# Gathers written out with row numbers from the record table, and register loads of six and eight numbers at once

## What was changed

The gathers are no longer in a loop: all 834 stand one after the other in GpSimd's program. Each takes its row numbers straight from a column of `table`, waits by itself for the product that last read its buffer, and neither the copy to `from8` nor the `pace` addition is left. VectorE loads the bucket numbers of a turn in one register load of six, ahead of the turn's first addition. In the expert stage TensorE and VectorE load eight expert numbers once per eight tiles, and hold them; TensorE loads one number by itself for the second products of each eighth tile. The loops there start at a multiple of eight, so that seven more tiles stand before each loop.

```diff
-                def gather(t, s):
-                    e.wait_ge(f_emm.sem, f_emm.freed(t))
-                    e.wait_ge(f_from.sem, f_from.after(t))
-                    e.wait_ge(f_pace.sem, f_pace.after(t - 1))
-                    e.tensor_tensor(pace[:, 1:2], zeros[:, 0:1], zeros[:, 1:2], ALU.add).then_inc(f_pace.sem, 1)
+                for t in range(turns):
                     for j in range(GRP):
-                        e.indirect_dma_start(gathered[s][j][:, :], None, y_d,
-                                             bass.IndirectOffsetOnAxis(from8[s][:, j:j + 1], 0))\
-                            .then_inc(g_in[j].sems[s], 16)
-
-                def tile(m):
-                    for k in range(STEPS):
-                        gather(m * STEPS + k, k % 2)
-
-                woven(e, tile)
-                for t in range(FUSED * STEPS, turns):
-                    gather(t, t % 2)
+                        if t >= 2:
+                            e.wait_ge(f_emm.sem, f_emm.after(t - 2, j + 1))
+                        e.indirect_dma_start(gathered[t % 2][j][:, :], None, y_d,
+                                             bass.IndirectOffsetOnAxis(table[:, GRP * t + j, 0:1], 0))\
+                            .then_inc(g_in[j].sems[t % 2], 16)
...
-                def indices(t, s):
-                    e.wait_ge(f_emm.sem, f_emm.freed(t))
-                    e.tensor_copy(from8[s][:, :], table[:, bass.ds(GRP * t, GRP), 0]).then_inc(f_from.sem, 1)
-
-                def add(t, j):
-                    b = e.value_load(bucket_of_tile[0:1, bass.ds(GRP * t + j, 1)], min_val=0, max_val=TILES - 1)
+                def buckets(t):
+                    _, values = nc.values_load_multi_w_load_instructions(
+                        bucket_of_tile[0:1, bass.ds(GRP * t, GRP)], engines=[mybir.EngineType.DVE], min_val=0,
+                        max_val=TILES - 1,
+                        skip_runtime_bounds_check_because="bucket_of_tile is a count of ends, cut at TILES - 1")
+                    return values
+
+                def add(t, j, b):
...
                     if ahead:
                         hot(t + 1, 1 - s)
+                    values = buckets(t)
                     for j in range(GRP):
-                        add(t, j)
+                        add(t, j, values[j])
...
-                    if ahead and not (isinstance(t, int) and t + 2 >= turns):
-                        indices(t + 2, s)
...
+        def round_of_experts(engine, t):
+            _, values = nc.values_load_multi_w_load_instructions(
+                expert_of_tile[0:1, bass.ds(t, ROUND)], engines=[engine], min_val=0, max_val=EXPERTS - 1,
...
                 def first_products(t, s):
-                    n = expert(e, t)
+                    if s == 0:
+                        held[:] = round_of_experts(mybir.EngineType.PE, t)
+                    n = held[s]
...
                 def second_products(t, s):
-                    n = expert(e, t)
+                    n = expert(e, t) if s == ROUND - 1 else held[s]
...
                 def bias(t, s):
-                    n = expert(e, t)
+                    if s == 0:
+                        held[:] = round_of_experts(mybir.EngineType.DVE, t)
+                    n = held[s]
...
                 def sum_rows(t, s):
-                    n = expert(e, t)
+                    n = held[s]
...
-                           first=first, period=ROUND)
+                           first=first, period=ROUND, peel=ROUND - 1)
```

More of the change, by code:

```diff
@@ L1506, in gps_layer_kernel @@
         row_f = Ds.sb("row_f", [P, ETILES])
-        from8 = Ds.two("from8", [P, GRP], I32)
         gathered = [[Ds.sb(f"gathered{s}_{j}", [P, D]) for j in range(GRP)] for s in range(2)]
@@ L1530, in gps_layer_kernel @@
         s_rowf = sem("s_rowf")
-        f_from = flow("f_from")
-        f_pace = flow("f_pace")
         g_in = [transfers(f"g_in{j}_", credit=0) for j in range(GRP)]
@@ L1544, in gps_layer_kernel @@
         f_pf, f_sum, f_xm = flow("f_pf5"), flow("f_sum5"), flow("f_xm5")
-        flows = [f_from, f_pace, *g_in, f_hot, f_emm, f_add, x_in, xn_in, qs_in, xm_out, f_qs, f_tq, f_qh, f_ql, f_po,
+        flows = [*g_in, f_hot, f_emm, f_add, x_in, xn_in, qs_in, xm_out, f_qs, f_tq, f_qh, f_ql, f_po,
                  f_xnb, f_y, f_st, f_mv, f_dev, f_rs, f_u, f_tu, f_uh, f_ul, f_ph, f_hb, f_hg, f_th, f_hh, f_hl,
@@ L1815, in tile @@
                     turn(m * STEPS + 6, 0, lambda: mixed(m), lambda: low_q(m + 1))
-                indices(0, 0)
-                indices(1, 1)
                 hot(0, 0)
@@ L2321, in expert @@
             return e.value_load(expert_of_tile[0:1, bass.ds(t, 1)], min_val=0, max_val=EXPERTS - 1)
+        def round_of_experts(engine, t):
+            _, values = nc.values_load_multi_w_load_instructions(
+                expert_of_tile[0:1, bass.ds(t, ROUND)], engines=[engine], min_val=0, max_val=EXPERTS - 1,
+                skip_runtime_bounds_check_because="expert_of_tile is a count of ends, cut at EXPERTS - 1")
+            return values
         with nc.Block() as block:
@@ L2374, in _ @@
             def _(e):
+                held = []
                 def first_products(t, s):
-                    n = expert(e, t)
+                    if s == 0:
+                        held[:] = round_of_experts(mybir.EngineType.PE, t)
+                    n = held[s]
                     e.wait_ge(f_hb.sem, f_hb.freed(t))
```

## What the kernel has to compute

```python
xn = _layernorm(x)
agg = jax.ops.segment_sum(xn[dst], src, num_segments=6250)   # row = src, col = dst
gnn = relu(xn @ self_w.T + self_b + agg @ neigh_w.T + neigh_b)
mix = flow_attention_and_mlp(xn)             # heads of 64, hidden layer of 256
x = x + gnn + mix
xf = _layernorm(x)
probs = softmax(xf @ Wr + br)
vals, idx = top_k(probs, 2)
cw = (one_hot(idx, 8) * vals[..., None]).sum(axis=1)
for e in range(8):                           # experts of 512 -> 256 -> 512
    h = relu(xf @ W1[e] + b1[e])
    out += cw[:, e, None] * (h @ W2[e] + b2[e])
return x + out
```

## The kernel as it stood

| | before |
|---|---|
| median of three runs (lowest, highest) | 3326.57 us (3321.1, 3329.28) |
| profiled execution, its span | 3322.64 us, 3320.1 us |
| TensorE busy | 2809.4 us (85%) |
| VectorE busy | 2262.2 us (68%) |
| GpSimd busy | 2177.2 us (66%) |
| ScalarE busy | 682.4 us (21%) |
| stage of the edge sum, first gather's start to last add's | 1468.6 to 2599.4 us |
| stage of the experts, first to last product of the first layer | 2845.8 to 3308.3 us |

### Its profile

The page is one execution under the profiler, slowest core; times in us unless marked ns, Lnnn a source line. Parts: engine busy times, 40 slices in busy tenths (PEclk is TensorE's granted clock), DMA queues, the critical chain, the costliest instruction groups (busy, mean ns, idle before and its releaser), DMA issues. The chain is left out here.

```text
span 3320.1 us, 49498 instructions
## 1 busy us (share of the span) xinstructions
PE 2809.4 (85%) x11444; PEld 1850.7 (56%) x11445; DVE 2262.2 (68%) x3685; ACT 682.4 (21%) x1191; POOL 2177.2 (66%) x2636
## 2 busy tenths in 40 slices
PE   4869999989978938968888888888888696799898
PEld 1438888745566727744334333433433594577687
DVE  9945555466577527857777777777777798566566
ACT  1013333211111103311010010101001362233233
POOL 0047777688888877757777777777777443565565
PEclk9979999999989969989999999999999656899999
DMA  2414444365656453447777677767777883576554
GB/s 102 132 51 154 150 151 153 129 231 180 233 194 236 164 203 122 131 140 224 214 221 219 210 222 218 221 212 220 218 214 201 226 287 96 189 258 224 169 194 146
DMA packets 283792, 619.17 MB, mean 186 GB/s; under 512 B 57670, under 2 KB 62799, under 8 KB 283624
## 3 DMA queue, kind: packets, MB, share of 16 engines
q0 software_dynamic: 120416, 316.67, 31.8%
q1 hardware_dynamic: 135656, 249.51, 22.1%
q10 hardware_dynamic: 27552, 51.39, 4.3%
HBM read 461.65 MB, written 161.39 MB: 188 GB/s over the span
## 5 line engine op out<-in xcount | busy, mean ns | idle before, releaser
L212 POOL DMA_INDIRECT rec_d<-rec,to x782 | 884.1, 1131 | 229.5 <-issue 226.6
L1607 POOL DMA_INDIRECT gathered<-y_d,from x834 | 795.5, 954 | 234.0 <-issue 212.4
L1628 PE MATMUL PA<-gathered,onehot 128*128 128x512 f32 x1668 | 822.4, 626 | 81.7 <-DMA gathered<-y_d,from 72.8
L1723 DVE TENSOR_TENSOR agg<-agg,PA 128x512 f32 x834 | 572.3, 686 | 217.7 <-PE PA L1628 118.2
L1628 PEld LDWEIGHTS PA<-gathered,onehot 128*128 128x128 f32 x1668 | 299.6, 196 | 513.9 <-issue 270.2
L1710 DVE TENSOR_TENSOR onehot<-PC,row_f 128x768 f32<-128x768 f32 x139 | 132.3, 952 | 72.3 <-PE PA L1628 72.3
L2448 DVE TENSOR_TENSOR ZLm<-PTZm,ZHm 128x512 fp32r<-128x512 f32 x112 | 77.5, 692 | 151.7 <-ACT ZHm L2426 151.7
L206 POOL COPY to<-place_i 128x17 int32 (+3 forms) x72 | 17.8, 247 | 197.1 <-DVE place_i L607 172.0
L2381 PE MATMUL PHm<-e_hi,ZHm 128*128 x448 | 137.8, 308 | 5.2 <-DVE ZLm L2448 4.2
L2345 POOL DMA_INDIRECT ZX<-zx_d,from_m x112 | 109.9, 981 | 28.2 <-issue 19.5
L2381 PE MATMUL PHm<-e_hi,ZLm 128*128 x448 | 126.3, 282 | 0.0
(11 more groups left out here) (451 smaller groups left out, 6633.8 us busy)
## 6 DMA issues: line engine op xcount, KB each, us to landing
Qc<-q_d SPq DMA_DIRECT2D x14, 1792.0 KB, 10.8
Kc<-k_d SPq DMA_DIRECT2D x14, 1792.0 KB, 10.6
gathered<-y_d,from POOLq DMA_INDIRECT x834, 3.7
xn_d<-XN SPq DMA_DIRECT2D x49, 256.0 KB
q_d<-Q SPq DMA_DIRECT2D x49, 256.0 KB, 2.0
k_d<-K SPq DMA_DIRECT2D x49, 256.0 KB
v_d<-V SPq DMA_DIRECT2D x49, 256.0 KB, 2.0
XNc<-xn_d ACTq DMA_DIRECT2D x49, 256.0 KB
```

The lines of the kernel that those rows point to most:

```text
L212: e.indirect_dma_start(dest, bass.IndirectOffsetOnAxis(to[s][0:rows, j:j + 1], 0), rec[s][0:rows, 2 * j:2 * j + 2], None).then_inc(scat.se ...
L1607: e.indirect_dma_start(gathered[s][j][:, :], None, y_d, bass.IndirectOffsetOnAxis(from8[s][:, j:j + 1], 0))\
L1628: e.matmul(PA[j][:, :], onehot[s][:, j, :], gathered[s][j][:, :], start=True, stop=True)\
L1723: e.tensor_tensor(rows, rows, PA[j][:, :], ALU.add).then_inc(f_add.sem, 1)
```

## A guess before measuring

The prediction took GpSimd to pace the edge sum, with VectorE close to binding after the change. From 3326.6 us it took 55 for the edge sum and 10 for the expert stage: 3261 us, from 3228 to 3300.

## On the chip

Faster: a run takes 2.5% less time than it did.

The changed kernel takes 3241.8 us in the median (3239.76 to 3247.74), against 3325.1 us for the kernel before: a ratio of 0.9753 (95% interval 0.9742 to 0.9765), or 83 us less. The prediction was 3261 us, between 3228 and 3300.

What follows compares the result with a forecast made beforehand.

Steps and rivals of the forecast that it cites:

- the stall for the jump back: Edge sum: VectorE's idle time ahead of the one-hot matrices, 72.3 us, about 3.3 us per pass, is its loop's jump back.
- its 72 us in VectorE's load after the change: Edge sum: the loop's 72 us stay and count in the 1056 us that VectorE needs after the change.
- 90 us of additions and waits: Edge sum: `pace` additions and the waits ahead of them take 90 us of GpSimd's queue, which the change removes.
- the 1046 us: Edge sum: GpSimd's need after the change, 795.5 us of gathers plus 834 gaps of 0.30 us, 74 us less.
- the feared widening to 0.45 us: Edge sum: waits ahead of every gather widen the 0.30 us gap; GpSimd needs 1171 us, kernel about 3368; slower: chance 0.08.
- 1065 us for an edge sum limited by GpSimd and VectorE together: Edge sum: GpSimd at 1046 us and VectorE at 1056 us, nearly the same load, give about 1065 us, 55 saved.
- 10 us were credited: Expert stage: of 13.3 us idle ahead of the operation that follows a register load on VectorE, 10 us are saved.
- TensorE's loads were held to be hidden: Expert stage: TensorE's register loads hide behind the round between ScalarE and VectorE; no saving is counted for them.

## Afterwards

### Why the time was right and the reason wrong

**The main cause.** VectorE's loop in the edge sum was 307 instructions long, and at each of its jumps back VectorE stood still for about 3.4 us (72.3 us in 21 times) while a packet of the instruction queue brought code; GpSimd's next gathers wait for VectorE's copy of their row numbers, and so stood still with it. Loading six bucket numbers at once shortened the loop and removed the stall. With that part alone the edge sum fell from 1131.5 to 1077.0 us and the kernel from 3320.6 (in the runs beside it) to 3263.2 us; with the whole change the edge sum takes 1079.4 us.

**That it is the loop's length, and not the loads.** With six numbers per load in every second turn only, 241 instructions, the stall was gone (1.6 us) and the whole gain there (1078.0 us, 3262.5 us), though half of the single loads remained. The trace of the kernel before says the same by itself. GpSimd's small addition opens each turn of six gathers, and the one that waits for the copy that the jump delayed is the only one to come late:

```profile
2101.51 0.20 POOL L1605 TENSOR_TENSOR pace<-zeros 128x1 f32<-128x1 f32 x1
2109.09 0.20 POOL L1605 TENSOR_TENSOR pace<-zeros 128x1 f32<-128x1 f32 x1
2119.47 0.19 POOL L1605 TENSOR_TENSOR pace<-zeros 128x1 f32<-128x1 f32 x1 [2.80 <-DVE from L1716]
2127.03 0.20 POOL L1605 TENSOR_TENSOR pace<-zeros 128x1 f32<-128x1 f32 x1
```

Here the turns take 7.58, 10.38 and 7.56 us. Over the whole loop one turn of each pass takes 10.1 us in the median and the other five 7.6 to 7.8, with all their single loads, which is the pace of the changed kernel. With two node tiles per pass, 319 instructions, the stall came back in the changed kernel (36.5 us in 10 times). The instruction queue moved 141, 146 and 90 packets where the loop had 307, 294 and 319 instructions, and 34, 35 and 39 where it had 175, 241 and 162: 4.6 to 4.9 packets for each pass of a long loop. In every kernel that stalled, packets of this queue started within the stalls, one in each with 307 and with 319 instructions and one to three with 294, and within no jump of the short loops. The traces show the stall, at 3.4 to 4.6 us a jump on average, in the loops of 294, 307 and 319 instructions, and not in those of 162, 175 and 241.

**The step that failed.** The prediction took the stall for the jump back, and saw that it delayed GpSimd through the copy; both were right. But it held that the stall would stay, counting its 72 us in VectorE's load after the change, and gave the gain to the gathers written out, which were to free GpSimd of 90 us of additions and waits. With the gathers alone written out the stall was there, 97.0 us of it, the edge sum took 1126.1 us, 5 less than before, and GpSimd waited for products instead of for the copy. It overlooked that six numbers per load take 22 instructions per turn out of the loop, 132 per pass, and that with 175 left in place of 307 its code is no longer fetched at each jump.

**What written-out gathers were worth.** The addition on GpSimd, 28 us of busy time, was to go; but it stood in the gap of 0.30 us that is there between two gathers anyway. Six gathers with the addition took 7.59 us, six without it 7.58 us, since a written-out gather, which reads its row numbers from the wide table, took 960 ns in the median in place of 946 (whether for the table or for standing outside a loop was not tried). So GpSimd's need was not the 1046 us that the prediction added up from the old gathers and their gaps: 834 gathers took 1062 us from the first start to the last end, with hardly any wait but the gap of 0.30 us, so the feared widening to 0.45 us did not come. With both kinds of register loads changed and the gathers left in their loop, the edge sum took 1078.7 us against 1079.4.

**Why the sum came out.** The prediction put 1065 us for an edge sum limited by GpSimd and VectorE together, 55 us less; measured were 52.1 less. That is partly luck. GpSimd's need was put 16 us too low, at 1046 in place of 1062 us; the prediction came to 1065 only because it added 19 us for a VectorE held up by the very stall that went away. GpSimd's pace of about 1.26 us per gather is what is left in either way of writing the gathers, so a sum from it lands near the truth whatever removes the stall.

**The expert stage.** 10 us were credited, from the 13.3 us of idle time behind VectorE's register loads, and TensorE's loads were held to be hidden. The stage behind the edge sum became 18.3 us shorter, the first layer's products 16.6 us. With eight numbers per load on VectorE alone they gained 4.2 us; the other 12.4 came with TensorE's loads. That term was too small and its cause half wrong. TensorE's loads alone were not run, so whether they would have given all 16.6 by themselves is open.

**What stays open.** Twelve gather buffers bridged ten stalls of 3.65 us in the changed kernel, and not 21 of 4.6 us with single loads. With the gathers alone written out, VectorE's additions did not catch up between two jumps: from the end of a turn's first gather to its first addition it took 5 us at the first jump and 11 from the third on, until the buffers were full and GpSimd waited, beyond its gaps of 0.30 us, for 1.7 to 4.2 us in each pass, 2.8 on average. With the longer loop and no single loads that time was back at 5 us before every jump. Number and length of the stalls, and the single loads beside them, were not told apart there. Where between 241 and 294 instructions the stall begins, and whether the loop's place in the program matters, were not tried. And the times give the written-out gathers 14 us alone, and 5 to 13 us on top of the rest, of which the edge sums in the traces show 5 and none.

### What to carry to other kernels

Count the instructions of a hardware loop, register loads and their arithmetic with them: VectorE's paid 3.4 to 4.6 us at a jump on average with 294, 307 and 319 instructions, and nothing of the kind with 162, 175 and 241, and a register load that fetches several values was worth most by the code it saved. An idle stretch of about the same length once per pass, with 4.6 to 4.9 packets more per pass on the instruction queue, was here code on its way, though the view named a TensorE product as its releaser. And before crediting the removal of a small operation, look whether it stands in a gap that is there without it, as the addition of 0.20 us in the 0.30 us between two gathers.

### What the runs showed of the hardware that was not expected

Between two indirect gathers on GpSimd lie 0.30 us in which nothing else of the queue is seen; with an addition of 0.20 us between them it was 0.37 us in the median, only 0.07 more (0.02, the 0.20 and a gap of 0.15). Gathers with a semaphore wait each, written out 834 times, kept the same gap of 0.30 us in the changed kernel, and no gap was longer than 0.32 us. And removing register loads from TensorE's queue shortened a tile from 3.87 to 3.73 us in the median, where they had been taken to be hidden behind the work of ScalarE and VectorE.
